# Another order of the side tasks between the chunks of an attention and expert kernel

### What is the reference?

```python
def _L0_attn_ref(x, Wq, Wk, Wv, Wo):
    q = shape_heads(x @ Wq.T)
    k = shape_heads(x @ Wk.T)
    v = shape_heads(x @ Wv.T)
    q = q * cos + rotate_half(q) * sin
    k = k * cos + rotate_half(k) * sin
    scores = jnp.einsum('bhqd,bhkd->bhqk', q, k) * scale
    scores = jnp.where(causal, -jnp.inf, scores)
    attn = jax.nn.softmax(scores, axis=-1)
    out = jnp.einsum('bhqk,bhkd->bhqd', attn, v)
    out = out.transpose(0, 2, 1, 3).reshape(B, S, E)
    return out @ Wo.T
...
    logits = x @ w_router.T
    _, top_idx = jax.lax.top_k(logits, TOP_K)
    mask = jax.nn.one_hot(top_idx, E, dtype=logits.dtype).sum(axis=1)
    scores = jax.nn.sigmoid(logits) * mask
    masked_inputs = scores.T[:, :, None] * x[None, :, :]
    gate_up = jnp.einsum('eth,ehf->etf', masked_inputs, gate_up_proj)
    gate, up = jnp.split(gate_up, 2, axis=-1)
    expert_out = jnp.einsum('etf,efh->eth', up * jax.nn.silu(gate), down_proj)
    shared = jax.nn.silu(x @ w_gate.T) * (x @ w_up.T) @ w_down.T
    out = shared + expert_out.sum(axis=0)
...
x = x + _L0_attn_ref(_layernorm(x, axis=-1), ...)
x = x + _L0_ffn_ref(_layernorm(x, axis=-1), ...)
```

### What was edited?

`extras` gives the tasks other places between the chunks and in part other units; ACT and DVE take a task's result in the chunk behind which TensorE runs it; the five steps of `split_maxima` go into chunks 0 to 2 instead of 0 to 4; the steps of `place` go from units g = 2 and 3 into g = 3 and the g = 0 behind it (for the last batch but one all into the last unit); the projections of a batch go from one unit into three; layer-norm work on DVE and POOL moves with them. The operations and their shapes stay as they are.

```diff
...
     b, g = divmod(u, UB)
     out = []
     if 0 < u < U:
-        out += [(at, "pv", (u - 1, kt)) for at, kt in enumerate(PV_ORDER[1:])] + [(4, "ott", u - 1)]
+        out += [(at, "pv", (u - 1, kt)) for at, kt in enumerate(PV_ORDER[1:])] + [(7 if g == 2 else 6, "ott", u - 1)]
     if g == 0 and 0 < b < B:
-        out += [(2, "v", b)]
+        out += [(3, "v", b)]
     if u + 1 < U:
-        out += [(4, "mt", u + 1)]
+        out += [(5, "mt", u + 1)]
     if u < U:
-        out += [(6, "pv", (u, 0))]
+        out += [(8, "pv", (u, 0))]
+    if g == 1 and b + 2 < B:
+        out += [(7, "xn1t", b + 2)]
     if g == 2 and b + 2 < B:
-        out += [(6, "xn1t", b + 2)]
+        out += [(0, "proj", (b + 2, 0))]
     if g == 3 and b + 2 < B:
-        out += [(at, "proj", (b + 2, i)) for i, at in enumerate((0, 2, 6, 8))]
-    if g == 0 and b > 0:
-        out += [(6, "attnt", b - 1), (8, "wo", b - 1)]
+        out += [(0, "proj", (b + 2, 1)), (9, "proj", (b + 2, 2))]
+    if g == 0 and 2 <= b + 1 < B:
+        out += [(2, "proj", (b + 1, 3))]
     if g == 1 and b > 0:
-        out += [(7, "xn2t", b - 1), (8, "logits", b - 1)]
+        out += [(1, "attnt", b - 1), (3, "wo", b - 1)]
     if g == 2 and b > 0:
-        out += [(2, "rank", b - 1)]
+        out += [(2, "xn2t", b - 1), (4, "logits", b - 1)]
+    if g == 3 and b > 0:
+        out += [(3, "rank", b - 1)]
     if u >= U - 2:
 
         k0 = (u - (U - 2)) * (EARLY // 2)
...
         ("add", 3), ("place", (9, 10))]
 ORDER = PROLOGUE + [(t, a) for u in range(U) for _, t, a in extras(u)] + TAIL
 
-LAYERNORMS = [(0, 0), (1, 0), (2, 0), (0, 1), (3, 0), (1, 1), (2, 1), (3, 1)]
+LAYERNORMS = [(0, 0), (1, 0), (2, 0), (3, 0), (0, 1), (1, 1), (2, 1), (3, 1)]
 
 P0_USES = [x for x in ORDER if x[0] in ("xn1t", "v", "mt", "attnt", "xn2t")]
 P1_USES = [x for x in ORDER if x[0] in ("proj", "ott", "wo", "logits", "rank")]
...
                 for i in range(NC):
                     exp_chunk(u, i)
                     for after, name, arg in todo:
-
-                        if min(after + 1, NC - 1) == i:
+                        if after == i:
                             task(name, arg)
-                    if g == 2 and b > 0 and i == 2:
+                    if g == 2 and b > 0 and i == 7:
                         half_tanh(b - 1)
             for name, arg in TAIL:
                 if name == "silu":
...
                 for i in range(NC):
                     if u + 2 < U:
                         reduce_chunk(u + 2, i)
-                    if u + 1 < U and i < 5:
-                        split_maxima(u + 1, i)
+                    if u + 1 < U and i < 3:
+                        split_maxima(u + 1, 2 * i)
+                        if i < 2:
+                            split_maxima(u + 1, 2 * i + 1)
                     for at, name, arg in todo:
-
-                        if min(at + 1, NC - 1) != i:
+                        if at != i:
                             continue
                         if name == "proj":
                             rope(*arg)
...
                                 dve.wait_ge(v_copied, B)
                             nc.vector.tensor_copy(early_sb[arg], a_ring[arg % len(a_ring)][:, :]
                                                   ).then_inc(early_read, 1)
-                    if g == 1 and b > 0 and i < 2:
-                        if i == 0:
+                    if g == 1 and b > 0 and i in (4, 5):
+                        if i == 4:
                             dve.wait_ge(p1_read, p1("wo", b - 1) + 1)
-                        ln_stats(b - 1, 1, i)
-                    if g == 2 and b > 0 and 3 <= i < 10:
+                        ln_stats(b - 1, 1, i - 4)
+                    if g == 0 and b + 2 < B and i in (8, 9):
+                        ln_stats(b + 2, 0, i - 8)
+                    if g == 2 and b > 0 and i == 9:
+                        expert_scale(b - 1)
+                    if g == 3 and 0 < b < LAST and i >= 3:
                         place(b - 1, i - 3)
-                    if g == 3 and b > 0 and i < 7:
-                        place(b - 1, i + 7)
-                    if g == 2 and b > 0 and i == 5:
-                        expert_scale(b - 1)
-                    if g == 1 and b + 2 < B and i in (7, 8):
-                        ln_stats(b + 2, 0, i - 7)
+                    if g == 0 and b > 1 and i < 7:
+                        place(b - 2, i + 7)
+                    if g == 3 and b == LAST and i >= 3:
+                        place(b - 1, 2 * (i - 3))
+                        place(b - 1, 2 * (i - 3) + 1)
             for name, arg in TAIL:
                 if name == "ott":
                     normalise(arg)
...
                     split(1, qk, i)
             for u in range(U):
                 b, g = divmod(u, UB)
-                if g == 1 and b > 0:
-                    root()
-
                 n, qk = (b + 2, 0) if g == 3 else (b + 1, 1)
                 splits = g in (0, 3) and 2 <= n < B
+                if g == 2 and b > 0:
+                    ln_apply(b - 1, 1)
                 select(u, 0)
                 if splits:
                     for i in range(3):
                         split(n, qk, i)
-                if g == 1 and b > 0:
-                    ln_apply(b - 1, 1)
-                if g == 2 and b + 2 < B:
+                if g == 1 and b + 2 < B:
                     ln_apply(b + 2, 0)
                 select(u, 1)
+                select(u, 2)
                 if splits:
                     for i in range(3, 5):
                         split(n, qk, i)
-                if g == 2 and b > 0:
+                if g == 3 and b > 0:
                     expert_rows(b - 1)
-                select(u, 2)
+                if g == 1 and b > 0:
+                    root()
                 select(u, 3)
-                if g == 1 and b + 2 < B:
+                if g == 0 and b + 2 < B:
                     root()
             bound = pool.to_reg(NT * P - 1)
             token_bound = pool.to_reg(B * S - 1)
```

### What did one profiled run look like?

The page is one execution under the profiler, slowest core; times in us unless marked ns, Lnnn a source line. Parts: engine busy times, 40 slices in busy tenths (PEclk is TensorE's granted clock), DMA queues, the critical chain, the costliest instruction groups (busy, mean ns, idle before and its releaser), DMA issues.

```text
span 347.2 us, 6343 instructions
## 1 busy us (share of the span) xinstructions
PE 280.8 (81%) x2068; PEld 142.2 (41%) x2092; DVE 224.1 (65%) x607; ACT 152.6 (44%) x321; POOL 136.3 (39%) x169
## 2 busy tenths in 40 slices
PE   7896978667867887678677688789988759999992
PEld 3432333233344343344333244333355525666661
DVE  7898756676767689777569866757747912333331
ACT  1310255363564455356346456446653004555550
POOL 3028020353456433654514022423117741655563
PEclk9997558899999699999679899889999998999998
DMA  7174126622507805225423032012101233343310
GB/s 240 59 232 132 46 83 216 194 68 87 157 16 230 226 23 156 76 66 184 125 61 89 7 96 50 3 45 61 34 2 62 106 111 95 100 127 111 85 48 0
DMA packets 31655, 33.94 MB, mean 98 GB/s; under 512 B 3993, under 2 KB 25375, under 8 KB 31613
## 3 DMA queue, kind: packets, MB, share of 16 engines
q1 hardware_dynamic: 29864, 30.39, 29.5%
q0 software_dynamic: 1760, 3.16, 2.7%
HBM read 19.62 MB, written 14.51 MB: 98 GB/s over the span
## 4 chain that ended last, share of the span: by engine, by line
PE 55%; DVE 26%; issue 8%; POOL 3%; ACT 3%; DMA 2%; POOLq 0%; SPq 0%; DVEq 0%; ACTq 0%
DVE mxp L964 11%; PE ot L600 10%; PE a L741 8%; PE b L516 6%; PE a L490 3%; PE p L532 3%; PE b L759 2%; PE b L750 2%; PE p L577 2%; PE ot L759 2%; PE p L684 2%; PE b L490 2%; DVE mparts L988 2%; PE p L587 2%; ACT pt L804 2%
## 5 line engine op out<-in xcount | busy, mean ns | idle before, releaser
L804 ACT ACTIVATE pt<-b 128x512 f32<-128x512 f32 x160 | 93.2, 597 | 110.4 <-PE b L516 109.0
L964 DVE TENSOR_REDUCE mxp<-a 128x4 f32<-128x512 f32 x107 | 72.9, 687 | 35.8 <-PE a L490 31.4
L1422 POOL TENSOR_SCALAR_AFFINE_SELECT pt<-pt 128x512 f32<-128x512 f32 x64 | 39.9, 636 | 131.5 <-ACT pt L804 131.4
L516 PE MATMUL b<-qst,kst 54*128 54x256 bf16 (+3 forms) x256 | 59.1, 329 | 7.5 <-ACT pt L804 3.7
L600 PE MATMUL ot<-pt,vaug 128*32 128x256 f32 (+3 forms) x512 | 55.8, 514 | 6.0 <-issue 5.4
L964 DVE TENSOR_REDUCE mxp<-b 128x4 f32<-128x512 f32 x53 | 36.5, 688 | 18.6 <-PE b L490 15.3
L490 PE MATMUL a<-kst,qst 48*128 48x128 bf16 (+1 forms) x342 | 43.7, 252 | 1.1 <-DVE kst L1221 0.7
L516 PEld LDWEIGHTS b<-qst,kst 54*128 54x128 bf16 x256 | 20.2, 98 | 54.4 <-issue 25.3
L1485 POOL DMA_INDIRECT out<-pt x31 | 30.1, 970 | 30.4 <-DVE pt L1328 30.1
L1320 DVE TENSOR_TENSOR pt<-a,pt 128x256 f32<-128x256 f32 x31 | 13.2, 425 | 41.1 <-ACT pt L902 41.1
L741 PE MATMUL a<-wgu_sb,pt 128*128 x62 | 33.3, 620 | 0.0
(11 more groups left out here) (185 smaller groups left out, 461.1 us busy)
## 6 DMA issues: line engine op xcount, KB each, us to landing
wgu_sb<-in_w_gu SPq DMA_DIRECT2D x16, 256.0 KB, 3.4
pt<-rows_scr SPq DMA_DIRECT2D x31, 128.5 KB, 2.1
rows_scr<-zrow SPq DMA_DIRECT2D x7, 514.0 KB, 4.2
qst<-q_scr SPq DMA_DIRECT2D x30, 96.0 KB, 2.8
kst<-k_scr SPq DMA_DIRECT2D x30, 96.0 KB, 2.8
wdn_sb<-in_w_dn SPq DMA_DIRECT2D x16, 128.0 KB, 3.4
q_scr<-parts SPq DMA_DIRECT2D x4, 384.0 KB, 2.6
k_scr<-parts SPq DMA_DIRECT2D x4, 384.0 KB, 3.2
```

The costliest lines, as they stand in the source:

```text
L516: mm = pe.matmul(to[:, col:col + KEY_WIDTH[kt]], kst[rows_z, slot_, kt * P:(kt + 1) * P], qst[rows_z, slot_, kt * P:S], start=True, stop=True,
L804: nc.scalar.activation(pt[:, u % 2, S * i:S * (i + 1)], b_ring[c % len(b_ring)][:, :], ACT.Exp, scale=SCALE).then_inc(b_read, 1)
L964: nc.vector.tensor_reduce(to, scores, AX.X, ALU.max).then_inc(a_read, 1)
L1422: nc.gpsimd.affine_select(out=v, in_=v, pattern=[[0, HU], [1, P]], compare_op=ALU.is_ge, fill=fill, base=0, channel_multiplier=-1).then_in ...
```

### How long did it take before?

| | |
|---|---|
| median of 3 runs (lowest, highest) | 348.34 us (348.32, 358.01) |
| profiled execution, its own time | 349.11 us |
| its span in the profile | 347.2 us |
| TensorE busy / VectorE / ScalarE / GpSimd | 280.8 / 224.1 / 152.6 / 136.3 us |
| mean granted TensorE clock | 0.913 of full speed |
| shares of the chain that ended last | TensorE 55%, VectorE 26%, issue 8% |

### What was expected?

The prediction took TensorE's in-order waits for side tasks in the units, 20.8 us on the chain, as the bound. It summed 348.3 - 12.5 + 0.5 = 336.3 us, so 336 us, range 326 to 345 us.

### Did it help?

New time over old: 0.931, so faster.

The changed kernel took 324.74 us (median of 4 runs, 323.02 to 327.05). Its ratio to the kernel before is 0.931, with a 95% interval of 0.923 to 0.939, so it is faster by 6.9%. The ratios leave slow runs out, which are longer at a lower granted clock than the others of their kernel, while the medians are of all runs; of the changed kernel with results taken one chunk later only one run (327.87 us) was not slow, so it has no interval, and as its profiled execution and that of the kernel before with both the sooner taking and the earlier maxima were slow ones, the idle times of these two are shown but not compared.

A forecast was written before the change was run, and what follows sets the result against it.

The forecast's parts named there:

- The bound: In the 16 units no engine is busy throughout; TensorE, in order, waits 20.8 us for side tasks' inputs or banks.
- 0.6 x 20.8 = 12.5 us: In the units, three fifths of TensorE's three waits (13.0, 5.4, 2.4 us) come back, under 1 us a unit.
- Not all of it comes back: In the units, VectorE's own 10 to 13 us a unit end last more often, so only three fifths is counted.
- The ranking steps move to emptier units: Ranking steps filling VectorE in the unit with g = 2 move to emptier units; no size of its own.
- splitting the maxima by chunk 2: Maxima split by chunk 2 instead of 4: with the later transpose, most of TensorE's 13.0 us wait should go.
- transposing them behind chunk 5: Maxima transposed behind chunk 5: with the earlier split, most of TensorE's 13.0 us wait should go.
- The second layer norm on GpSimd: GpSimd's second layer norm lies close ahead of its transpose, a reason not all comes back; no size of its own.
- The last unit: It now holds all ranking steps of a batch on VectorE, estimated to add 0.5 us.
- The other side: Same-chunk results leave VectorE and ScalarE no slack, losing half a microsecond a unit: 356 us; slower by over 2%: chance 0.07.

### Why the time fell by twice what was forecast

The main cause is that TensorE stood idle far less between the chunks: in the stretch from unit 0 to unit 14 its idle time fell from about 37.1 to 15.5 us, by 21.6 us, and the stretch shortened by 25.3 us, with a gain of 24.7 us in the span. (The trace before shows 42.5 us of idle time, of which 5.4 us are matmuls adding the causal mask that ran and that the trace lacks.) The other 3.7 us are TensorE's busy time, about 153.8 and 150.1 us, with the granted clock up from 0.90 to 0.94. No one part of the change did it. Against the kernel before, the maxima split earlier gave alone a ratio of 0.976, results taken a chunk sooner 0.982, the new places of the tasks 0.968; the places with the sooner taking gave 0.945, the sooner taking with the earlier maxima 0.944, all three 0.931. The three ratios multiply to 0.928, so within the intervals the parts add up.

- The bound was read rightly: in the units no engine was full, and TensorE waited, in its own order, for inputs and banks of side tasks. The Trainium skill (Perfetto Trace Analysis, section Identifying Performance Opportunities, Optimization Strategy) tells to find the gaps of the engine in question and what it waits for, and to "determine how to make those dependencies start sooner, or complete faster"; the trace agrees, with those 21.6 us. The same section of the Trainium skill says that a gap that repeats can mean too little SBUF or PSUM; here the same eight PSUM banks did, with their tasks in another order.
- The direction was right and the size was not. Forecast were 336 us, in a range of 326 to 345; measured were 324.74 us, 1.3 us under the range. The step that failed is the term "0.6 x 20.8 = 12.5 us", the part of three waits of TensorE that was to come back. The three, for the maxima, the copy of the attention sums and one rotation, make 19.0 us of this stretch. The list of TensorE's waits in it held 36.4 us in all (without the unrecorded products), the others being mainly for the exponentials (3.7), the router logits (3.6, named "issue"), the transposed attention (3.1), a second kind of rotation (1.9), the ranks (1.4) and the DMA of the maxima (3.4); it holds 15.1 us now. The 19.0 us went whole, and of the others, but for the DMA, 1.0 us is left. What grew is the wait for the DMA (3.4 to 8.2 us), those for score banks that VectorE reads (0.3 to 5.1 us) and one of 0.8 us for a layer norm. In place of three fifths of 20.8 us, 21 of some 36 us came back, and 3.7 us of busy time besides, for which the forecast had no term.
- "Not all of it comes back, since VectorE's own 10 to 13 us a unit then end last more often" held in some units only. In the changed kernel TensorE is busy 11.04 of 11.50 us in the unit with g = 2 of the second batch, two units on VectorE is, for 13.88 of 14.30 us. Its waits for score matrices fell from 48.1 us to 15.9 in the stretch, so it had more room than the prediction gave it.
- "The ranking steps move to emptier units" was half right: the unit with g = 0 of the next batch is full with them, as the one with g = 2 had been.
- That splitting the maxima by chunk 2 takes their wait away was right: alone it did so (11.2 us before), and the kernel gained about 8 us. That transposing them behind chunk 5 helps was not borne out: with the places alone, so with that transpose and the slow split, the wait was 14.2 us, against 11.2 before. It was not tried with the transpose back behind chunk 4. From the copy of the maxima to the next unit's first product 3.5 us pass, of which the DMA takes 2.05 us, and TensorE gets through the chunks left behind the transpose in less, which would explain why the wait for that DMA grew from 3.4 to 8.2 us; this is argued from the trace and was not tried.
- The second layer norm on GpSimd, named as a risk, cost TensorE nothing in this stretch: the one wait for GpSimd, 0.8 us, ended at 55.1 us, in unit 1, and was for the first layer norm of a later batch.
- The last unit was put at 0.5 us; the part behind the stretch, which holds more than that unit, grew by 3.5 us, to 113.0. In its first 22.4 us (19.6 before) TensorE is busy 1.3 us longer, since tasks now stand behind the transpose of the maxima, so not all of it is loss.
- The other side, that results taken in the same chunk leave the readers waiting and cost half a microsecond a unit, fell: that part alone was faster, with a ratio of 0.982 (0.968 to 0.997). VectorE did wait for the projections, 7.4 us in that kernel, but its waits for score matrices fell from 48.1 to 31.4 us.

What stays open is which of the places matters most: the distance between tasks of one bank, the projections over three units, or the ranking steps in other units. They were only run together. Open too is what the sooner taking brings beside both other parts (without it the runs took 327.87 to 337.64 us, too far apart to tell), and whether the higher granted clock gave the 3.7 us of busy time.

### What carries over to other kernels?

When several engines work through fixed lists, take the idle time of the engine on the chain in one stretch (length less busy time) as the sum to be had, and list all its waits; adding up three of them gave 19.0 of 36.4 us. A wait named "issue" can be real, as the 3.6 us before the router logits were, which the change took away, or a product that the trace lacks, as 5.4 us here: compare the count of products with that of their weight loads first. A move of side tasks pays in several small parts, here 2 to 3% each, so leaving out each part in turn says more than looking for the one that did it. Where a task feeds a DMA that the next unit needs, count what the engine has left to do behind it: a faster list leaves less time to hide the transfer.

### What did the runs show of the hardware?

Taking results sooner lengthened another wait (the maxima, from 11.2 to 17.3 us) and still made the kernel faster, so a wait that grows in the list is no sign of a loss by itself. The granted clock in the stretch was 0.90 before and 0.94 after, with TensorE's idle time down from about 37.1 to 15.5 us and its busy time from about 153.8 to 150.1 us; what of the latter is the clock's doing was not tried. The profile can lack products that ran: in the trace of the kernel before 42 of the 64 matmuls that add the causal mask are recorded beside all 64 of their weight loads, in that of the changed kernel all 64 are.
